# Turning the weight branch round so that the body that runs stands directly behind it

## What was changed

On both engines the condition of the weight branch is turned round: the common body is now written as the If and the general one as the Else. On VectorE the work that followed the branch (the last low parts of the hidden values, the check of the down weights) is put into a function that each body calls at its end, so that the two paths join later, ahead of the wait for the third flag and the results. On TensorE they join as before, ahead of the down products. The mask branch and the down-flag branch keep their form.

```diff
+            def hidden_rest():
+                hidden_lo(0, HC - 1, HC - 1)
+                for n in range(AGAIN_LOADS):
+                    check_down(n)
+                dve.wait_ge(down_checked, AGAIN_LOADS)
+                largest(2, weight_max[:, 2 * DC:2 * DC + AGAIN_LOADS])
+                for c in range(HB):
+                    hidden_lo(1, c, c)
+                set_down_flag()
+                for c in range(HB, HC):
+                    hidden_lo(1, c, c)
+
             dve.wait_ge(tg_ready, 1)
             dve.wait_ge(flag_set, 2)
-            with dve.If(dve.value_load(general[1][0:1, 0:1], min_val=0, max_val=1) == 1):
+            with dve.If(dve.value_load(general[1][0:1, 0:1], min_val=0, max_val=1) == 0):
+                ffn(False)
+                hidden_rest()
+            with dve.Else():
                 ffn(True)
-            with dve.Else():
-                ffn(False)
-
-            hidden_lo(0, HC - 1, HC - 1)
...
+                hidden_rest()
...
-            with pe.If(weight_flag == 1):
+            with pe.If(weight_flag == 0):
+                ffn(False)
+            with pe.Else():
                 ffn(True)
-            with pe.Else():
-                ffn(False)
```

## The program it belongs to

```python
x = x + tanh(g_xattn[0]) * xattn(layernorm(x), ctx, ctx, mask)
x = x + tanh(g_ffn[0]) * ffn(layernorm(x))

def xattn(q, k, v, mask):
    qp, kp, vp = relu(q @ Wq + bq), relu(k @ Wk + bk), relu(v @ Wv + bv)
    logits = relu(qp @ kp.T) / sqrt(512) + mask
    return relu(logits @ vp)

def ffn(x):                      # w_* are int32 in -127 .. 127, HIDDEN = 1536
    gate, up = x @ (w_gate / 127).T, x @ (w_up / 127).T
    return (silu(gate) * up) @ (w_down / 127).T
```

## The kernel as it stood

| | us |
|---|---|
| runs | 246.34, 246.86, 253.28 |
| median | 246.86 |
| the profiled execution, its own time | 246.56 |
| its span, slowest core (all: 243.1 to 244.7) | 244.7 |
| TensorE matmuls busy | 238.1 (97%) |
| VectorE busy | 175.1 (72%) |
| ScalarE busy | 116.3 (48%) |
| GpSimd busy | 57.5 (23%) |

### One profiled run, no edit

One profiled execution on the slowest core, in us unless ns is written; L12 is line 12 of the kernel. 1 busy time (PEld: TensorE's weight loads), 2 busy tenths in 40 slices (PEclk: granted clock), 3 DMA queues, 4 the chain that ended last, 5 costly groups with the idle time before them and its releaser, 6 DMA issues.

```text
span 244.7 us, 3021 instructions; the slowest of 8 cores (243.1 to 244.7 us)
## 1 busy us (share of the span) xinstructions
PE 238.1 (97%) x1073; PEld 196.7 (80%) x1073; DVE 175.1 (72%) x280; ACT 116.3 (48%) x203; POOL 57.5 (23%) x74
## 2 busy tenths in 40 slices
PE   4999999999999999999999999999999999999995
PEld 2788888888888888888788888888888888888885
DVE  4437893897977789884497979698898699942111
ACT  3427546556523453261755797676676675000000
POOL 0200342005000000000699000955959000000000
PEclk9999999999999999999999999999999999999999
DMA  5995999997995000000000000000000980004121
GB/s 134 293 251 156 295 304 363 317 334 225 289 312 177 5 5 0 0 0 4 8 0 3 0 0 0 3 3 1 0 0 2 260 254 0 1 8 171 46 81 44
DMA packets 10250, 26.62 MB, mean 109 GB/s; under 512 B 856, under 2 KB 1248, under 8 KB 10224
## 3 DMA queue, kind: packets, MB, share of 16 engines
q1 hardware_dynamic: 7296, 16.26, 21.3%
q0 software_dynamic: 2928, 10.03, 14.5%
HBM read 24.19 MB, written 2.10 MB: 107 GB/s over the span
## 4 chain that ended last, share of the span: by engine, by line
PE 97%; DMA 1%; DVE 0%; issue 0%
PE banks L1352 8%; PE banks L1353 8%; PE acc L1353 7%; PE acc L1352 7%; PE acc L1149 6%; PE acc L1147 6%; PE acc L1148 6%; PE banks L1148 6%; PE banks L1149 6%; PE banks L1147 6%; PE banks L1431 4%; PE banks L1430 4%; PE acc L1431 3%; PE acc L1430 3%; PE acc L1278 1%; PE acc L1282 1%
## 5 line engine op out<-in xcount | busy, mean ns | idle before, releaser
L1431 PE MATMUL banks<-gate_up,value_hidden 128*128 128x512 f32 x48 | 18.7, 389 | 0.0
L478 POOL TENSOR_TENSOR staged<-turned 128x512 f32<-128x512 f32 x4 | 5.0, 1286 | 58.1 <-DVE turned L720 58.1
L994 DVE SCALAR_TENSOR_TENSOR rows<-acc,small,rows 128x512 f32<-128x512 f32 (+1 forms) x4 | 2.7, 684 | 15.6 <-PE acc L1431 13.5
L749 DVE TENSOR_REDUCE small<-gate_up 128x1 f32<-128x1536 f32 x8 | 13.6, 1739 | 0.0
L776 DVE BATCH_NORM_STATS2 bn<-rows 128x6 f32<-128x512 f32 x16 | 10.1, 683 | 4.1 <-DMA rows<-x_dram 4.0
L1147 PE MATMUL acc<-shared,key_query 128*128 128x512 f32 x32 | 12.7, 398 | 0.0
L1147 PE MATMUL acc<-value_hidden,key_query 128*128 128x512 f32 x32 | 12.6, 395 | 0.0
L1352 PE MATMUL acc<-turned,gate_up 128*128 128x512 f32 x32 | 12.6, 392 | 0.0
L1430 PE MATMUL banks<-gate_up,turned 128*128 128x512 f32 x32 | 12.5, 392 | 0.0
L1149 PE MATMUL acc<-shared,key_query 128*128 128x512 f32 x32 | 12.5, 391 | 0.0
L1149 PE MATMUL acc<-value_hidden,key_query 128*128 128x512 f32 x32 | 12.5, 390 | 0.0
(11 more groups left out here) (232 smaller groups left out, 718.3 us busy)
## 6 DMA issues: line engine op xcount, KB each, us to landing
mask_rows<-mask_t_dram SPq DMA_DIRECT2D x4, 1024.0 KB, 15.3
gate_up<-wu_t_dram POOLq DMA_DIRECT2D x4, 768.0 KB, 14.3
gate_up<-wg_t_dram POOLq DMA_DIRECT2D x4, 768.0 KB, 10.2
gate_up<-wd_t_dram POOLq DMA_DIRECT2D x4, 768.0 KB, 10.2
raw<-x_t_dram SPq DMA_DIRECT2D x2, 1024.0 KB, 12.1
rows<-x_dram SPq DMA_DIRECT2D x8, 256.0 KB, 13.9
out_dram<-rows SPq DMA_DIRECT2D x7, 256.0 KB, 2.1
rows<-first_in_dram SPq DMA_DIRECT2D x3, 512.0 KB, 8.8
```

Source lines behind the costliest of these rows:

```text
L478: pool.tensor_tensor(z0[:, i, :], z_hi[:, i, :].bitcast(f32), z_lo[:, i, :].bitcast(f32), ALU.add).then_inc(z0_ready, 1)
L749: nc.vector.tensor_reduce(weight_max[:, i:i + 1], gate_up_piece(gate_up_order[i])[1].bitcast(f32), AX.X, ALU.max, apply_absolute_value=Tru ...
L1431: last = mm(tile[:, :], hid_lo(b, c)[:, cols], down_again[c], start=False, stop=(c == HC - 1))
```

## Expected

The prediction took TensorE to bound the kernel where the change acts, busy 238.1 of 244.7 us. From 246.86 us it took 0.4 us for the branch and added 0 for the join: 246.4 us, range 245.8 to 247.4 us.

## Measured

Change in run time: +2.7%.

The changed kernel takes 253.22 us in the median of 6 runs; the ratio to the kernel before is 1.0266 (95% interval 1.0236 to 1.0296), which is some 6.5 us slower. The time lies above the forecast range of 245.8 to 247.4 us.

What follows compares the result with a forecast made beforehand.

Steps and rivals of the forecast that it cites:

- the idle at the weight branch: TensorE, before the first feed-forward product: 0.48 us idle, read as the jump to the Else body; some 0.4 us goes.
- the price of nothing for the join: TensorE, ahead of the down products: the new jump at the body's end costs 0, at most some tenths of a us.
- the mask and down-flag branches: TensorE's other jumps over general bodies: 24 matmuls each between flag and jump, and neither shows in the list of waits.
- the sum: Whole kernel: 246.86 us, less 0.4 us at the weight branch, plus 0 for the join, gives 246.4 us.
- The strongest way to be wrong: TensorE's join: its jump stalls 2.67 us against 0.48 us saved, kernel 249.0 us; chance of over 2% slower 0.01.
- VectorE's side: VectorE: its 2.67 us delay before the residual shrinks; its new jump falls into 3.44 us idle ahead of the first result.

## Review

### Why the prediction was wrong

The main cause: TensorE's common body now ends in a jump over the whole general body (some 520 matmuls in the program), to the down products. The 16 KB block of instructions that the jump needs is fetched by DMA, and at that moment the reload of the down weights, 4 x 768 KB, fills the DMA engines. On the slowest core TensorE stood idle for 4.7 us between the last gate and up product and the first down product, and then ran at half the granted clock for some 6 us, which cost another 2.8 us. With the same jump over a general body of one product the kernel took 246.11 us instead of 253.22 us; with the reload cut to 4 x 32 KB it took 247.42 us, and the same cut in the kernel before changed nothing (246.89 us). So of the loss of some 7 us against a free join, about 1.3 us is the jump on quiet DMA engines and the rest, 5.8 us, is the reload's doing: the fetch put off by about 3 us, and the clock drop behind the longer idle.

Point by point:

- That the idle at the weight branch would go was right. The prediction took 0.4 us for it; without the new stall the kernel is 0.27% faster (0.9960 to 0.9985), about 0.7 us, and the trace of before has 0.64 us there (118.88 to 119.75 us, less the pitch of 0.23 us).
- The step that failed is the price of nothing for the join ("hundreds of products before it and no flag to read, so I give it no price"). In its place the join cost 3.0 to 4.8 us of idle, and 1.4 to 2.8 us of slow products behind it. The step rested on the mask and down-flag branches, whose jumps don't show among the waits (the prediction gives both 24 matmuls between flag and jump; in the program the down flag has 16). How many products lie ahead of a jump is not how far ahead TensorE reaches it. With the small reload the block's fetch starts only 1.1 to 1.6 us ahead of the last product's start, and 2.6 to 3.0 us pass from there to the first down product: about 1.1 us of idle even then. At the old branch, in the kernel before, it started 2.0 to 2.2 us ahead. The program has a wait for a copy of ScalarE's in front of each of the last two block products, which may be what keeps the lead short; that was not tried by itself.
- The prediction left out what the DMA engines do at each place. In the kernel before, the slowest core shows this at the branch and around the join (stretch: its length, busy time of TensorE, its weight loads, VectorE, ScalarE, GpSimd, then TensorE's granted clock, DMA share and GB/s):

```profile
118.00:125.00 7.00, 6.52 (x29) 5.07 (x28) 4.33 (x8) 4.10 (x7) 6.76 (x7) 1.00 0.02 5
191.00:194.00 3.00, 3.00 (x15) 2.48 (x14) 1.46 (x3) 1.92 (x4) 0.00 (x0) 1.00 1.16 286
194.00:197.00 3.00, 3.00 (x15) 2.47 (x14) 2.63 (x5) 1.86 (x4) 0.00 (x0) 1.00 1.13 295
197.00:200.00 3.00, 3.00 (x15) 2.49 (x14) 2.90 (x5) 2.24 (x6) 0.00 (x0) 1.00 1.15 343
```

  A jump moved from the one place to the other goes from idle DMA engines to full ones. On the changed kernel's slowest core the fetch started at 198.7 us, 2.3 us behind the last product, as the reload ran out.
- The clock was not in the sum. After 0.9 to 1.3 us of idle the clock stayed at its full level; after 3.0 to 4.8 us seven to fourteen intervals on each core were slow, for 1.4 to 2.8 us. In between, with TensorE's part of the change alone, it fell on some cores and not on others after idles of 2.5 to 2.9 us, so the length of the idle alone does not decide it.
- The strongest way to be wrong was named rightly in kind, a stall at the join as long as VectorE's 2.67 us at its branch, for 249.0 us. It was given too little chance and too small a size, 2.67 us where 3.0 to 4.8 us and the slow products behind it came.
- VectorE's side, that its idle goes and that its new jump falls where it waits anyway, came out as said for that part by itself: it starts the residual without the 2.67 us of idle, and with VectorE's part alone the kernel took 246.63 us (ratio 0.9999). Together with TensorE's part it may not be free: the idle at the join is 3.0 to 4.8 us with both, and 2.5 to 3.6 us with TensorE's part alone.

The Trainium skill, in its page "Runtime: NRT & Kernel Launch", section "Instruction fetch mechanics", says that prefetch is sequential and that a taken branch to a target outside of the current window must fetch it by DMA before execution goes on. By that rule the far jump stalls and the short one doesn't; the runs agree, with 253.22 us for the one and 246.11 us for the other. The turn of the branch removes no jump of this kind but moves it, from 119 us to 197 us; from 116 to 125 us, on the slowest core, the trace after has no 16 KB block on the queue that brings these instructions, and the one before has two.

What stays open: how the fetch is ordered against the reload's packets on the engine that carries it. Its start falls 9.1 to 11.3 us behind the reload's first packet in all eight cores of the changed kernel, 0.1 to 2.9 us ahead of the last packet.

### What to carry to other kernels

Where two long bodies stand one behind the other, each path has one far jump: the second body's at the branch, over the first, and the first body's at its own end, over the second. Turning the condition round only chooses which of them the common path takes. Put that jump where the engine is far ahead of its work and the DMA engines are quiet; look at the DMA share at the place before moving one there. A short body to jump over took the whole loss away here. On TensorE count the granted clock with it: an idle of 3 to 5 us cost up to another 2.8 us here, one of about 1.1 us cost nothing more, and after 2.5 to 2.9 us both came.

### What else the runs showed

From the start of the block's fetch to the first product behind a far jump pass 2.4 to 3.0 us on all cores, at the old branch and at the join, with the whole and with the small reload. The fetch itself is short (one 16 KB packet, 0.9 to 1.5 us); what varies is when it starts.

A VectorE instruction can stand behind a whole row of GpSimd instructions. With TensorE's branch alone turned round (257.72 us), a tensor_scalar of VectorE that has a median of 0.54 us started at 125.71 us and ended at 133.44 us, 0.3 us after GpSimd's last addition of an unbroken row, on the slowest core; on four of eight cores the span was 6 to 9 us longer than on the rest. In a core where the same instructions of VectorE took 0.9 to 1.0 us each beside GpSimd's, two of GpSimd's rows of two additions took 1.8 us instead of 1.4 us. The Trainium skill, page "SBUF — State Buffer", section "SBUF: two separate sides", says that a GpSimd instruction, and one of VectorE that has two SBUF inputs or runs in a mode that uses two ports, take a shared port pair under an exclusive lock for the whole instruction. That this tensor_scalar is of that kind no run here shows; the row agrees as far as one blocks the other, and shows the block lasting over about ten of GpSimd's instructions, not one. That a start of VectorE some tenths of a microsecond sooner or later decides it was not tried by itself.

The kernel before may have the same event. In 21 of its 38 runs beside the experiments one or two of its cores have a span of 250.7 to 253.2 us, and the others of 243 to 246 us. With VectorE's part of the change alone none of the 10 runs has such a core, while 8 of the 13 runs of the kernel before beside them do. In the profiled executions the tensor_scalar in question starts 3.6 to 3.8 us behind the first of GpSimd's additions in the kernel before, and 0.9 to 1.5 us behind it with VectorE's part alone. So VectorE's part may take these long cores away, which the ratios above, to the shorter runs, don't count. No trace shows a long core of the kernel before; that it is the same event is not shown.
